# A graph attention layer: the adjacency cast and transposed by DMA instead of on TensorE

**Profile.** How to read it: one execution, slowest core, us unless ns; L and a number is a source line. 1 busy time by engine, 2 the same in 40 slices (tenths; PEclk the granted TensorE clock), 3 DMA queues, 4 the chain that set the end, 5 groups by cost and what they waited for, 6 DMA issues and landing times.

```text
span 224.4 us, 5502 instructions
## 1 busy us (share of the span) xinstructions
PE 209.4 (93%) x1817; PEld 206.4 (92%) x1817; DVE 183.2 (82%) x404; ACT 157.1 (70%) x349; POOL 144.7 (64%) x176
## 2 busy tenths in 40 slices
PE   7268998999999999999999999999999999999990
PEld 6258998999999999999999999999999999999990
DVE  3178887878998998799789978997999799879425
ACT  2333679879978677878786977788778767787602
POOL 2343317219867669866975897589569956986650
PEclk9966999999999999999999999999999999999999
DMA  5596000233333322730463055207331631100011
GB/s 133 176 374 229 4 0 0 90 97 100 93 101 103 106 73 81 221 110 9 123 204 93 0 151 176 93 0 227 100 93 47 207 105 61 47 3 0 0 50 47
DMA packets 14165, 22.05 MB, mean 98 GB/s; under 512 B 1093, under 2 KB 5833, under 8 KB 14153
## 3 DMA queue, kind: packets, MB, share of 16 engines
q1 hardware_dynamic: 13712, 21.76, 30.6%
q10 hardware_dynamic: 440, 0.14, 0.2%
HBM read 19.80 MB, written 2.10 MB: 98 GB/s over the span
## 4 chain that ended last, share of the span: by engine, by line
PE 89%; DMA 4%; DVE 4%; issue 1%; SPq 1%; ACT 0%; DVEq 0%; ACTq 0%
PE bank L909 14%; PE bank L915 14%; PE bank L910 14%; PE bank L917 14%; PE bank L916 13%; PE bank L849 11%; PE bank L886 7%; DMA a_all<-in_L_gnn_a_sa_dram 4%; PE bank L829 1%; DVE dot_junk L728 1%; PE bank L873 1%; DVE hnT_lo L609 1%; DVE mixed L705 0%; SPq L265 0%; DVE stats L590 0%
## 5 line engine op out<-in xcount | busy, mean ns | idle before, releaser
L347 POOL TENSOR_TENSOR e_lo<-e,e_hi 128x512 fp32r<-128x512 f32 x64 | 86.2, 1347 | 44.8 <-ACT e_hi L475 44.6
L634 DVE SCALAR_TENSOR_TENSOR score<-neg_sl,own 128x256 f32 (+1 forms) x128 | 83.2, 688 | 0.0
L915 PE MATMUL bank<-h_hi,e_hi 128*128 128x258 f32 x256 | 72.6, 284 | 0.0
L917 PE MATMUL bank<-h_hi,e_lo 128*128 128x258 f32 x256 | 72.2, 282 | 0.0
L916 PE MATMUL bank<-h_lo,e_hi 128*128 128x256 f32 x256 | 71.9, 281 | 0.0
L909 PE MATMUL bank<-g_hi,adjT 128*128 128x258 f32 x256 | 69.7, 293 | 0.0
L910 PE MATMUL bank<-g_lo,adjT 128*128 128x258 f32 x256 | 67.3, 283 | 0.0
L646 DVE COPY_PREDICATED e<-bank,score 128x512 f32<-128x512 uint16 x64 | 48.3, 755 | 15.8 <-ACT adjT L470 15.6
L470 ACT ACTIVATE adjT<-bank 128x512 fp32r<-128x512 bf16 x64 | 38.1, 595 | 31.4 <-PE bank L917 30.5
L460 ACT ACTIVATE score<-score,own 128x256 f32<-128x256 f32 x128 | 57.7, 501 | 0.9 <-DVE score L634 0.7
L916 PEld LDWEIGHTS bank<-h_lo,e_hi 128*128 128x128 f32 x256 | 48.6, 190 | 0.0
(11 more groups left out here) (74 smaller groups left out, 230.5 us busy)
## 6 DMA issues: line engine op xcount, KB each, us to landing
adj_sb<-in_adj_dram SPq DMA_DIRECT2D x32, 512.0 KB, 3.9
out_dram<-y SPq DMA_DIRECT2D x7, 256.0 KB, 2.2
x_sb<-in_x_dram SPq DMA_DIRECT2D x3, 512.0 KB, 11.6
x_sb<-in_x_dram SPq DMA_DIRECT2D x2, 256.0 KB, 2.9
w_sa_sb<-in_L_gnn_W_sa_dram SPq DMA_DIRECT2D x1, 256.0 KB, 6.8
a_all<-in_L_gnn_a_sa_dram SPq DMA_DIRECT2D x1, 256.0 KB, 9.8
w_cat<-in_L_gnn_W_gcnb_dram SPq DMA_DIRECT2D x1, 256.0 KB, 9.9
out_dram<-y SPq DMA_DIRECT2D x2, 128.0 KB, 1.7
```

The source lines that it names most:

```text
L347: nc.gpsimd.tensor_tensor(e_lo[:, t % RING], e[:, t % ERING], e_hi[:, t % RING].bitcast(f32), ALU.subtract).then_inc(e_lo_ready, 1)
L634: last = nc.vector.scalar_tensor_tensor(score[:, t % RING, b, :], neg_sl[:, rows], own[:, j, RIGHT99:RIGHT99 + 1], neg_sl01[:, rows], ALU. ...
L915: nc.tensor.matmul(att_acc[r][:, 0:SUM], hi, h_hi[:, j, :], start=first, stop=False)
L917: last = nc.tensor.matmul(att_acc[r][:, 0:SUM], lo, h_hi[:, j, :], start=False, stop=final)
```

**Timings so far.**

| what | value |
|---|---|
| time, median of 3 runs | 226.34 us (225.7 to 227.05) |
| span of the profiled execution | 224.4 us |
| busy TensorE (matmuls) | 209.4 us, 93% |
| busy VectorE | 183.2 us, 82% |
| busy ScalarE | 157.1 us, 70% |
| busy GpSimd | 144.7 us, 64% |
| chain that ended last | PE 89%, DMA 4%, DVE 4% |
| transposes of the adjacency (L886) in that chain | 7% of the span |
| DMA | 22.05 MB, mean 98 GB/s |

**Task.**

```python
def layer(x, adj, W_sa, a_sa, W_gcnb, b_gcnb, Wa, ba, Wb, bb):   # x: after layer norm and relu
    type_sum = adj @ x
    attn_a = sigmoid(concatenate([type_sum, x], axis=1) @ Wa.T + ba)
    attn_b = sigmoid(concatenate([type_sum, x], axis=1) @ Wb.T + bb)
    h = x @ W_sa
    scores = (h @ a_sa[0, :256])[:, None] + (h @ a_sa[0, 256:])[None, :]
    e = where(adj != 0, exp(-leaky_relu(scores, 0.01)), 0.0)
    x_a = (e / (sum(e, axis=1, keepdims=True) + 1e-05)) @ h
    x_b = adj @ (x @ W_gcnb) + b_gcnb
    return sigmoid(attn_a * x_a + attn_b * x_b)

out = x + layer(maximum(layernorm(x), 0.0), adj, ...)
```

**Modification.** GpSimd issues eight DMAs that copy the adjacency, 256 rows at a time, to a bf16 tensor in DRAM. SyncE waits for each of these copies and then loads its blocks with DMA transposes, each of 256 rows by 512 columns, straight into the layout that the tiles use. TensorE's transposes and the PSUM staging are gone, and the four PSUM banks hold `score` instead, which was in SBUF. `adjT` and the mask are now read from the bf16 tiles in SBUF, and the masked copy no longer waits for `adjT`. The loops over the middle blocks are written out on every engine.

```diff
-        adj_sb = sb("adj_sb", [LOADS, RB, LOAD * TW])
-        score = sb("score", [RING, TB, ROWS])
+        adj_bf = nc.dram_tensor("adj_bf", (N, N), bf16, kind="Internal").ap()
+        adjT_b = sb("adjT_b", [LOADS, LOAD * TB, ROWS], bf16)
...
-        staged = [bank[4 + i][:, :].bitcast(bf16)[:, 0:TB * ROWS].rearrange("p (b r) -> p b r", b=TB)
-                  for i in range(RING)]
+        score = [bank[4 + i][:, :].rearrange("p (b r) -> p b r", b=TB) for i in range(RING)]
...
             def load(s, q):
                 cols = slice(q * LOAD * TW, (q + 1) * LOAD * TW)
-                sp.dma_start(adj_sb[:, q, :, :], adj_rows[s, :, :, cols]).then_inc(adj_loaded[q], 16)
+                sp.dma_start_transpose(adjT_b[:, q, :, :],
+                                       adj_bf[s * ROWS:(s + 1) * ROWS, cols]).then_inc(adj_loaded[q], 16)
...
             def load_block(s):
+                sp.wait_ge(adj_cast[s], 16)
                 for q in range(LOADS):
-                    sp.wait_ge(tile_transposed, TILES * (s - 1) + LOAD * (q + 1))
+                    if s:
+                        used = TILES * (s - 1) + LOAD * (q + 1)
+                        sp.wait_ge(e_ready, used)
+                        sp.wait_ge(adjT_ready, used)
+                        sp.wait_ge(adj_loaded[q], 16 * s)
                     load(s, q)
...
+            def cast(s):                                             # GpSimd
+                rows = slice(s * ROWS, (s + 1) * ROWS)
+                nc.gpsimd.dma_start(adj_bf[rows, :], adj[rows, :]).then_inc(adj_cast[s], 16)
...
+            cast(0)
             split_w_sa(0)
...
             normalise(1, 1)
+            cast(1)
...
             for g in range(2, GROUPS):
                 for half in range(2):
                     normalise(g, half)
+                cast(g)
                 scale_sl(g - 2)
...
             for t in range(2, STORE + 1):
                 step(0, t)
+                if t < BLOCKS - GROUPS + 2:
+                    cast(t + GROUPS - 2)
...
             def take_adj(s, t):                                      # ScalarE
-                act.wait_ge(tile_transposed, n + 1)
+                act.wait_ge(adj_loaded[t // LOAD], 16 * (s + 1))
...
-                nc.scalar.activation(adjT[:, t % RING], staged[t % RING], ACT.Copy).then_inc(adjT_ready, 1)
+                at = (t % LOAD) * TB
+                nc.scalar.activation(adjT[:, t % RING], adjT_b[:, t // LOAD, at:at + TB],
+                                     ACT.Copy).then_inc(adjT_ready, 1)
...
             def select(s, t):                                        # VectorE
                 dve.wait_ge(exp_ready, count)
                 dve.wait_ge(e_zeroed, count)
-                dve.wait_ge(adjT_ready, count)
-                nc.vector.copy_predicated(e[:, t % ERING], staged[t % RING].bitcast(u16),
-                                          score[:, t % RING]).then_inc(e_ready, 1)
+                dve.wait_ge(adj_loaded[t // LOAD], 16 * (s + 1))
+                at = (t % LOAD) * TB
+                nc.vector.copy_predicated(e[:, t % ERING], adjT_b[:, t // LOAD, at:at + TB].bitcast(u16),
+                                          score[t % RING]).then_inc(e_ready, 1)
...
-            def transpose_tile(s, t):                                # TensorE, four transposes a tile
...
-            with pe.Fori(1, BLOCKS - 1) as s:
+            for s in range(1, BLOCKS - 1):
                 sum_block(s)
```

More of the change, by code:

```diff
@@ L60, in graph_layer @@
     ERING = 4
-    STAGE_AHEAD = 4
-    STAGE_AT_ONCE = 2
     TAKE = 2
@@ L72, in graph_layer @@
     WARM = 18
-    assert TILES % RING == 0 and TAKE < RING == STAGE_AHEAD and STORE + 1 < TILES
-    assert TILES % STAGE_AT_ONCE == 0 and N == BLOCKS * ROWS
+    assert TILES % RING == 0 and TAKE < RING and STORE + 1 < TILES
+    assert N == BLOCKS * ROWS
     with ExitStack() as ctx:
@@ L85, in graph_layer @@
         ident = sb("ident", [P])
-        ident_b = sb("ident_b", [P], bf16)
         x_sb = sb("x_sb", [JB, D])
@@ L139, in graph_layer @@
         adj_acc, att_acc = bank[0:RB], bank[RB:2 * RB]
-        staged = [bank[4 + i][:, :].bitcast(bf16)[:, 0:TB * ROWS].rearrange("p (b r) -> p b r", b=TB)
-                  for i in range(RING)]
-        adj_b = adj_sb[:, :, :, :].bitcast(bf16).rearrange("p q r (j two) -> p q r j two", two=2)[:, :, :, :, 1]
+        score = [bank[4 + i][:, :].rearrange("p (b r) -> p b r", b=TB) for i in range(RING)]
         x_loaded = [sem(f"x_loaded{i}") for i in range(len(X_LOADS))]
@@ L151, in graph_layer @@
         rows_loaded = sem("rows_loaded")
+        adj_cast = [sem(f"adj_cast{s}") for s in range(BLOCKS)]
         adj_loaded = [sem(f"adj_loaded{q}") for q in range(LOADS)]
@@ L154, in graph_layer @@
         ident_ready = sem("ident_ready")
-        ident_b_ready = sem("ident_b_ready")
         consts_ready = sem("consts_ready")
@@ L182, in graph_layer @@
         e_zeroed = sem("e_zeroed")
-        tile_transposed = sem("tile_transposed")
         adjT_ready = sem("adjT_ready")
@@ L255, in graph_layer @@
         x_rows = x.rearrange("(b p) d -> p b d", p=P)
-        adj_rows = adj.rearrange("(s r p) j -> s p r j", p=P, r=RB)
         out_rows = out.rearrange("(s r p) d -> s p r d", p=P, r=RB)
@@ L283, in load_block @@
             def load_block(s):
+                sp.wait_ge(adj_cast[s], 16)
                 for q in range(LOADS):
-                    sp.wait_ge(tile_transposed, TILES * (s - 1) + LOAD * (q + 1))
+                    if s:
[3 more added lines that the diff above has]
+                        sp.wait_ge(adj_loaded[q], 16 * s)
                     load(s, q)
-            for q in range(LOADS):
-                load(0, q)
+            load_block(0)
             load_block(1)
-            with sp.Fori(2, BLOCKS) as s:
+            for s in range(2, BLOCKS):
                 load_block(s)
@@ L312, in _ @@
             nc.gpsimd.memset(own_bias[:, 2:OWN], 0.0).then_inc(consts_ready, 1)
-            pool.wait_ge(ident_ready, 1)
-            nc.gpsimd.tensor_copy(ident_b[:, :], ident[:, :]).then_inc(ident_b_ready, 1)
+            def cast(s):
+                rows = slice(s * ROWS, (s + 1) * ROWS)
+                nc.gpsimd.dma_start(adj_bf[rows, :], adj[rows, :]).then_inc(adj_cast[s], 16)
             def normalise(g, half):
@@ L395, in _ @@
             finish(0)
-            with pool.Fori(1, BLOCKS - 1) as s:
+            for s in range(1, BLOCKS - 1):
                 for at, t in body(s, STORE + 1):
@@ L459, in exponential @@
                     j = t * TB + b
-                    last = nc.scalar.activation(score[:, t % RING, b, :], score[:, t % RING, b, :], ACT.Exp,
+                    last = nc.scalar.activation(score[t % RING][:, b, :], score[t % RING][:, b, :], ACT.Exp,
                                                 bias=own[:, j, RIGHT01:RIGHT01 + 1])
@@ L567, in _ @@
             run(0)
-            with act.Fori(1, BLOCKS - 1) as s:
+            for s in range(1, BLOCKS - 1):
                 run(s)
@@ L630, in argument @@
                     dve.wait_ge(e_ready, s * TILES + t - RING + 1)
+                else:
+                    dve.wait_ge(hnT_lo_ready, DC * (GROUPS - 1 + t // 2))
                 rows = bass.ds(s * ROWS, ROWS)
@@ L633, in argument @@
                     j = t * TB + b
-                    last = nc.vector.scalar_tensor_tensor(score[:, t % RING, b, :], neg_sl[:, rows],
+                    last = nc.vector.scalar_tensor_tensor(score[t % RING][:, b, :], neg_sl[:, rows],
                                                           own[:, j, RIGHT99:RIGHT99 + 1], neg_sl01[:, rows],
@@ L787, in _ @@
             dve.wait_ge(sl01_ready, GROUPS)
-            with dve.Fori(1, BLOCKS - 1) as s:
+            for s in range(1, BLOCKS - 1):
                 run(s)
@@ L875, in spread_sl @@
                 last.then_inc(sl_spread, 1)
-            def transpose_tile(s, t):
[L878 to L888, removed]
             def sum_tile(s, t):
@@ L933, in _ @@
             products(6, 7)
-            pe.wait_ge(ident_b_ready, 1)
             products(8)
             spread_sl(1)
-            pe.wait_ge(hnT_lo_ready, DC * (GROUPS - 1))
-            transpose_tile(0, 0)
             products(9)
@@ L941, in _ @@
             products(10, 11)
-            transpose_tile(0, 1)
             products(12)
             spread_sl(2)
-            pe.wait_ge(hnT_lo_ready, DC * GROUPS)
             products(13)
-            transpose_tile(0, 2)
             products(14)
-            transpose_tile(0, 3)
             products(15)
```

**Forecast.** TensorE was taken to bound the kernel from about 18 us on: 226.3 - 14.8 + 1.5 + 2 + 1, about 216, taken as 215 us for slack, 8 times in 10 between 208 and 240 us.

**After the run.** The kernel now needs 3.3% more time.

The kernel became slower: 233.43 us (231.79 to 235.68, 4 runs) against 226.44 us (225.70 to 227.05, 4 runs), a ratio of 1.0328 with a 95% interval of 1.0219 to 1.0437.

A forecast was written before the change was run, and what follows sets the result against it.

The forecast's parts named there:

- What bounded the kernel, and the size of the removal: From about 18 us to the end TensorE bounds the kernel; removing 64 tiles' transposes at 0.23 us saves 14.8 us.
- eight tiles of 2.43 us: In the blocks, TensorE's pace without transposes was forecast as (5.33 - 0.46) / 2 = 2.43 us a tile.
- The other engines keep all their work: In the blocks, work stays unchanged: VectorE 2.38 us a tile, ScalarE 2.09 and GpSimd 2.08 us.
- VectorE within 2% of the new pace: In the blocks, VectorE's 17.89 us busy of 20, or 2.38 us a tile, nearly reaches TensorE's 2.43 us.
- 1 to 2 us allowed: At the block ends, VectorE's bursts may now reach TensorE; 1 to 2 us added, 1.5 in the sum.
- The first cast, "about 2 us": At the start, the cast shares busy DMA engines while the chain waits for `a_all`; about 2 us added.
- Four casts in the first block, "about 1 us": In the first block, GpSimd must also issue four casts; about 1 us added in all.
- The rival in which the transposed loads set the pace: After some 45 us of prologue, 32 loads at 6 us or more give about 237 us or more; slower had 0.35.

**Why the prediction was wrong.**

The forecast was 215 us, faster, with a chance of 0.35 for slower; the kernel took 233.4 us against 226.4 us. The main cause is that the time taken from TensorE did not shorten a block, because VectorE took over as the limit at almost the old pace: a block of eight tiles takes 21.05 us instead of 21.3 us, and VectorE is busy for 20.57 us of it. Around it, the casts of the adjacency delay the start and stop the kernel once, which turns a small gain (222.4 us with the casts moved out of the way) into a loss of 7 us.

- **What bounded the kernel, and the size of the removal: right.** TensorE was the limit and the transposes were 14.8 us of its chain. With the casts moved out of the way and GpSimd's subtraction replaced by a fill with zeros, so that the low part of the attention weights is left out of the sums, a block took 19.43 us with TensorE busy throughout; forecast were eight tiles of 2.43 us, 19.4 us. The time was then 212.65 us, where the kernel before, also with the fill, took 225.11 us: about 12 us for the change.

- **"The other engines keep all their work", VectorE within 2% of the new pace, 1 to 2 us allowed: the step that failed.** I took VectorE's 17.89 us of 20 as its work. It is work plus waits counted as busy: its instructions that read operands from SBUF stand until GpSimd's subtraction ends, and which of them do so depends on how the two engines fall against each other. When VectorE no longer waited for `adjT`, it met the subtractions elsewhere: in one block `logit` (4 elements a partition) grew from 0.17 to 1.01 us, `att_scale` (2 elements) from 0.16 to 1.12 us, and two `conv_gated` from 0.34 to 1.10 us each, while two `mixed` fell from 1.01 to 0.48 us each. Its busy time went from 19.15 to 20.57 us a block. With the subtraction replaced by a fill with zeros, and not one VectorE instruction changed, it was 16.10 us. In the kernel before, with its loops written out, the same fill took VectorE's busy time from 183.2 to 152.8 us and the time down by only 0.65%: the freed time became waiting for `adjT`, 46.6 us instead of 15.8 us. The lost pace is 21.05 - 19.43 = 1.6 us a block, about 13 us over 8 blocks; the timed runs put it at 9 to 10 us.

- **The first cast, "about 2 us": too small.** The cast reads 2 MB from 1.8 us on, just when the weights are loaded. With the cast moved to about 14 us, and nothing else, the kernel took 227.0 us, some 7 us less than with the change as it is. In the traces `a_all`, the weight vectors that the start waits for, landed after 15.3 us with the early cast, 8.5 us with the late one and 9.8 us in the kernel before. In the trace of the changed kernel TensorE sat idle for 9.3 us until 16.3 us and then had a granted clock of 0.50 (its 1.2 GHz level) from 18 to 24 us, where the kernel before had 0.72. The clock is not shown to be the cause: with the early cast and the other casts spread, the same stretch had 0.78, and the third masked copy still came at 55.11 us, against 48.34 us with the first cast late as well.

- **Four casts in the first block, "about 1 us": wrong kind of cost.** Issuing them took GpSimd 0.53 to 0.57 us each, but I priced only the issue. While they ran, the queue of transposed loads moved one packet of 256 bytes for each packet of the casts, which held 22 KB in the mean; the longest load took 20.9 us, and VectorE stood for 5.9 us. With the four casts spread over four blocks, and nothing else, the stop was gone and the kernel took 229.0 us, some 5 us less.

- **The rival in which the transposed loads set the pace, at 6 us or more each: right about the casts, wrong about the loads.** They landed in 3.1 us in the median, and with the casts moved out of the way no instruction waited for one. Sharing with the casts was the real part of it, as one stop and not as the pace. That the forecast of that case, 237 us, lies near the result is chance.

Added up for the timed kernels: the change is worth about 12 us when nothing else limits; VectorE's waits for GpSimd take back 9 to 10 us, the early cast 7 us and the four casts together 5 us. That leaves a loss of 9 to 10 us; measured is 7 us. The parts come from different sets of runs, and each is uncertain by some 2 or 3 us. Two things stay open: how much of VectorE's wait could be avoided with the subtraction kept, since no such kernel was tried, and whether the fill, at 0.53 us where the subtraction took 1.35 us, gave a part of the gain by shortening the way of a tile through GpSimd to TensorE.

**What to carry to other kernels.**

Before time is taken from the limiting engine, ask of the next one how much of its busy time is work: an instruction whose mean is far above its median (0.69 against 0.48 us for the score argument here), or that takes 1 us on two elements, may be waiting for another engine, and the wait can move and grow when the schedule changes, as it did here. Price a new DMA by when it runs and what shares the engines with it, not by its issue: here the casts' large packets in one queue starved the small ones of the loads in another. Issue bulk copies after the loads that the start hangs on, and one at a time.

**What the hardware showed that I had not expected.**

- A DMA transpose of 256 x 512 bf16 values landed in 3.1 us in the median in the changed kernel, also after its casts were over, and four of them a block with all the rest left the DMA engines about 70% idle in a block of 21.05 us.
- With the first cast issued at 14 us and the last four one per block, the last two blocks with a cast took 22.25 and 22.27 us, 1.2 us more than those without, as VectorE's busy time, though VectorE has nothing to do with a cast. In each, `den` and `one_plus`, each of a few elements a partition, took 2.19 and 2.13 us instead of 0.16 us (VectorE's timeline, one of the two blocks). GpSimd issued the cast at 112.23 us and then filled, subtracted and filled again until 115.06 us; both instructions ended by 115.09 us. In the block from 61 to 81 us, which also has a cast, they took 0.45 and 0.39 us and the block 20.35 us; why is not shown.

```profile
112.89 2.19 DVE L689 TENSOR_SCALAR den<-att_sum 128x2 f32<-128x2 f32 x1
112.96 2.13 DVE L693 TENSOR_SCALAR one_plus<-exp_neg 128x4 f32<-128x4 f32 x1
```

- GpSimd's fill delays VectorE far less than its subtraction does, but not never: with fills in place of the subtractions `conv_gated` still took 0.51 us in the mean, against 0.34 us in the steady block of the kernel before. Those with no fill beside them took 0.34 to 0.35 us, those that overlapped one 0.40 to 0.86 us.
